# Linear attention in eight layers with a mixture of experts: the key path as one fused VectorE operation per half, the query factor made by GpSimd

## The edit

The key path was: mk = min(exp(k), 1) - 1, elu_k = max(k + bk, mk) over 512 columns, then kk = elu_k + 1 by halves with its sum over the columns. It becomes mk = min(exp(k), 1) and kk = max(k + (bk + 1), mk) by halves with its sum in the same operation; bk + 1 is made once a layer. mq moves ahead of it, so that mk, mq and kk all stand ahead of the second norm's normalizing. GpSimd's qq = elu_q + 1 becomes qk = (elu_q + 1) * Ksum by halves, for which it also waits for the key's sum, and the small kpos moves there. Ln is one operation over 512 columns where it was two with a scale. The pair ck, nck becomes nck alone.

```diff
--- before.py
+++ after.py
@@ -55,11 +55,11 @@
         vt = [sb(f"vt{c}", [P, G]) for c in range(CH)]
         ek, eq = sb("ek", [P, G]), sb("eq", [P, G])
         mk, mq = sb("mk", [P, G]), sb("mq", [P, G])
-        kk, qq, kv_full = sb("kk", [P, G]), sb("qq", [P, G]), sb("kv_full", [P, G])
+        kk, qk, kv_full = sb("kk", [P, G]), sb("qk", [P, G]), sb("kv_full", [P, G])
         lden, dd = sb("lden", [P, G]), sb("dd", [P, G])
-        elu_k_sb, elu_q_sb, kpos = sb("elu_k_sb", [P, G]), sb("elu_q_sb", [P, G]), sb("kpos", [P, HB])
+        bk1, elu_q_sb, kpos = sb("bk1", [P, 1]), sb("elu_q_sb", [P, G]), sb("kpos", [P, HB])
         ksum, kvsum, rk = sb("ksum", [P, HB]), sb("kvsum", [P, HB]), sb("rk", [P, HB])
-        ck, nck = sb("ck", [P, HB]), sb("nck", [P, HB])
+        nck = sb("nck", [P, HB])
         g1, y1, g2, y2 = sb("g1", [P, G]), sb("y1", [P, G]), sb("g2", [P, G]), sb("y2", [P, G])
         hid = sb("hid", [P, FJ, G])
         xh = {k: sb(f"xh{k}", [P, T, D]) for k in "BDF"}
@@ -70,8 +70,8 @@
                                    for name in ("dif", "sq", "dif2", "mean"))
         ve = {k: sb(f"ve{k}", [P, T]) for k in rows}
         rs = {k: sb(f"rs{k}", [P, T]) for k in rows}
-        ones = sb("ones", [P, G])
         c_eps, c_lneps, c_half = sb("c_eps", [P, 1]), sb("c_lneps", [P, 1]), sb("c_half", [P, T])
+        c_tiny = sb("c_tiny", [P, HB])
         ct, sct = sb("ct", [P, NB]), sb("sct", [P, NB])
         wmod = sb("wmod", [P, 6 * D])
         mod = sb("mod", [P, 6, NB])
@@ -126,9 +126,9 @@
         ga_parts = sem("ga_parts")
         k_mm, q_mm, v_mm = sem("k_mm"), sem("q_mm"), sem("v_mm")
         ek_ready, eq_ready = sem("ek_ready"), sem("eq_ready")
-        elu_k, elu_q, kpos_ready = sem("elu_k"), sem("elu_q"), sem("kpos_ready")
+        bk1_ready, elu_q, kpos_ready = sem("bk1_ready"), sem("elu_q"), sem("kpos_ready")
         mk_ready, k_ready, mq_ready, q_ready = sem("mk_ready"), sem("k_ready"), sem("mq_ready"), sem("q_ready")
-        rk_ready, kv_ready, ck_ready, nck_ready = sem("rk_ready"), sem("kv_ready"), sem("ck_ready"), sem("nck_ready")
+        rk_ready, kv_ready, nck_ready = sem("rk_ready"), sem("kv_ready"), sem("nck_ready")
         lden_ready, dd_ready, v_ready = sem("lden_ready"), sem("dd_ready"), sem("v_ready")
         wo_mm, g1_ready, y1_ready = sem("wo_mm"), sem("g1_ready"), sem("y1_ready")
         ff1_mm, h_ready, ff2_mm, g2_ready, y2_ready = (sem("ff1_mm"), sem("h_ready"), sem("ff2_mm"),
@@ -229,6 +229,7 @@
                     sp.dma_start(wqkv[:], w_qkv[l]).then_inc(ld["wqkv"], 16)
                     sp.wait_ge(kv_ready, CH * l)
                     sp.wait_ge(elu_q, CH * l)
+                    sp.wait_ge(bk1_ready, l)
                     sp.dma_start(va[:], v_a[l]).then_inc(ld["va"], 16)
                 if not first:
                     sp.wait_ge(wo_mm, CH * l)
@@ -312,7 +313,7 @@
                     if has(a - 3):
                         pe.wait_ge(h_ready, 4 * (a - 3) + 4)
                     elif has(a - 1):
-                        pe.wait_ge(elu_k, a)
+                        pe.wait_ge(k_ready, a)
                     nc.tensor.matmul(ps_k[:], wqkv[:, 0:P], xs[c][:], start=True, stop=True).then_inc(k_mm, 1)
                     if has(a - 1):
                         pe.wait_ge(elu_q, a)
@@ -346,7 +347,7 @@
                         if (c - 2) % CH == 0:
                             pe.wait_ge(ld["wf1"], 4 * f + 16)
                     if j == 3:
-                        pe.wait_ge(elu_k, a + 1 if has(a) else NI)
+                        pe.wait_ge(k_ready, a + 1 if has(a) else NI)
                         if not has(a):
                             pe.wait_ge(h_ready, 4 * f)
                     if j == 0:
@@ -612,11 +613,7 @@
                     nc.scalar.preload_act_table_set(LN_SET)
                 if has(b):
                     act.wait_ge(q_ready, b + 1)
-                    act.wait_ge(k_ready, b + 1)
-                    for h in range(HB):
-                        ln = nc.scalar.activation(half(lden, h), half(qq, h), ACT.Ln,
-                                                  bias=c_eps[:, 0:1], scale=ksum[:, h:h + 1])
-                    ln.then_inc(lden_ready, 1)
+                    nc.scalar.activation(lden[:], qk[:], ACT.Ln, bias=c_eps[:, 0:1]).then_inc(lden_ready, 1)
                     act.wait_ge(lden_ready, b + 1)
 
                     nc.scalar.activation(dd[:], lden[:], ACT.Exp, bias=c_lneps[:, 0:1], scale=-1.0).then_inc(dd_ready, 1)
@@ -712,10 +709,10 @@
 
         @block.gpsimd
         def _(pool):
-            nc.gpsimd.memset(ones[:], 1.0).then_inc(consts_set, 1)
             nc.gpsimd.memset(c_half[:], -0.5).then_inc(consts_set, 1)
             nc.gpsimd.memset(c_eps[:], EPS_Z).then_inc(consts_set, 1)
             nc.gpsimd.memset(c_lneps[:], math.log(EPS_Z)).then_inc(consts_set, 1)
+            nc.gpsimd.memset(c_tiny[:], 1e-30).then_inc(consts_set, 1)
             pool.wait_ge(consts_set, 4)
 
             def rstd(k, n):
@@ -736,7 +733,12 @@
                     nc.gpsimd.tensor_tensor(y1[:], g1[:], xs[(c - 1) % CH][:], ALU.add).then_inc(y1_ready, 1)
                 if has(a):
                     pool.wait_ge(elu_q, a + 1)
-                    nc.gpsimd.tensor_tensor(qq[:], elu_q_sb[:], ones[:], ALU.add).then_inc(q_ready, 1)
+                    pool.wait_ge(k_ready, a + 1)
+                    nc.gpsimd.tensor_tensor(kpos[:], ksum[:], c_tiny[:], ALU.add).then_inc(kpos_ready, 1)
+                    for h in range(HB):
+                        qh = nc.gpsimd.tensor_scalar(half(qk, h), half(elu_q_sb, h), 1.0, ksum[:, h:h + 1],
+                                                     ALU.add, ALU.mult)
+                    qh.then_inc(q_ready, 1)
                 run(extra, "end")
                 if has(b):
                     rstd("B", b)
@@ -861,8 +863,8 @@
                     dve.wait_ge(nck_ready, b + 1)
                     dve.wait_ge(dd_ready, b + 1)
                     for h in range(HB):
-                        vv = nc.vector.tensor_scalar(half(vt[(c - 1) % CH], h), half(dd, h), nck[:, h:h + 1],
-                                                     ck[:, h:h + 1], ALU.mult, ALU.add)
+                        vv = nc.vector.tensor_scalar(half(vt[(c - 1) % CH], h), half(dd, h), 1.0,
+                                                     nck[:, h:h + 1], ALU.subtract, ALU.mult)
                     vv.then_inc(v_ready, 1)
                 run(extra, "before the last norm")
                 if has(d):
@@ -872,23 +874,25 @@
                     if c == 0:
                         dve.wait_ge(ld["va"], 16 * l + 16)
 
+                        nc.vector.tensor_scalar(bk1[:], va[:, 0:1], 1.0, None, ALU.add).then_inc(bk1_ready, 1)
+
                     dve.wait_ge(ek_ready, a + 1)
-                    nc.vector.tensor_scalar(mk[:], ek[:], 1.0, -1.0, ALU.min, ALU.add).then_inc(mk_ready, 1)
+                    nc.vector.tensor_scalar(mk[:], ek[:], 1.0, None, ALU.min).then_inc(mk_ready, 1)
+                    if c == 0:
+                        dve.wait_ge(bk1_ready, l + 1)
+                    dve.wait_ge(eq_ready, a + 1)
+                    nc.vector.tensor_scalar(mq[:], eq[:], 1.0, -1.0, ALU.min, ALU.add).then_inc(mq_ready, 1)
                     dve.wait_ge(mk_ready, a + 1)
-                    nc.vector.scalar_tensor_tensor(out=elu_k_sb[:], in0=ps_k[:], scalar=va[:, 0:1], in1=mk[:],
-                                                   op0=ALU.add, op1=ALU.max).then_inc(elu_k, 1)
+                    for h in range(HB):
+                        kh = nc.vector.scalar_tensor_tensor(out=half(kk, h), in0=half(ps_k, h), scalar=bk1[:, 0:1],
+                                                            in1=half(mk, h), op0=ALU.add, op1=ALU.max,
+                                                            accum_out=ksum[:, h:h + 1])
+                    kh.then_inc(k_ready, 1)
                 if has(d):
                     normalize("D", d, tiles(ps_d))
                 run(extra, "after the last norm")
                 if has(a):
 
-                    dve.wait_ge(eq_ready, a + 1)
-                    nc.vector.tensor_scalar(mq[:], eq[:], 1.0, -1.0, ALU.min, ALU.add).then_inc(mq_ready, 1)
-                    dve.wait_ge(elu_k, a + 1)
-                    for h in range(HB):
-                        kh = nc.vector.tensor_scalar(half(kk, h), half(elu_k_sb, h), 1.0, None, ALU.add, ALU.add,
-                                                     accum_out=ksum[:, h:h + 1])
-                    kh.then_inc(k_ready, 1)
                     dve.wait_ge(mq_ready, a + 1)
                     nc.vector.scalar_tensor_tensor(out=elu_q_sb[:], in0=ps_q[:], scalar=va[:, 1:2], in1=mq[:],
                                                    op0=ALU.add, op1=ALU.max).then_inc(elu_q, 1)
@@ -898,8 +902,6 @@
                 if has(a):
 
                     dve.wait_ge(k_ready, a + 1)
```

(7 more changed lines are left out.)

## The program it belongs to

```python
x: [8, 256, 128]
mod = (silu(c) @ wmod) -> sa, ca, ga, sb, cb, gb          # per batch row; |ga|, |gb| at least 0.25
h = layernorm(x) * (1 + ca) + sa
for each of 8 layers:                                      # L0_attn_ref
    Q = elu(x @ Wq + bq) + 1
    K = elu(x @ Wk + bk) + 1
    v = x @ Wv + bv
    KV   = sum over s of K * v
    Ksum = sum over s of K
    Z = 1 / (Q * Ksum + 1e-6)
    V = Q * KV * Z
    x = layernorm(gelu(V @ Wo + bo) + x) * ln1_s + ln1_b
    ff = gelu(gelu(x @ Wf1 + bf1) @ Wf2 + bf2)             # F = 512
    x = layernorm(ff + x) * ln2_s + ln2_b
x = x0 + ga * that
h = layernorm(x) * (1 + cb) + sb
x = x + gb * (shared expert + top-2 of 8 routed experts)(h)
```

## The kernel as it stood

| what | value |
|---|---|
| time, median of 3 runs | 579.0 us (578.59 to 581.25) |
| span of the profiled execution | 579.1 us |
| TensorE matmul / weight load | 528.0 us (91%) / 296.1 us (51%) |
| VectorE | 488.8 us (84%) |
| ScalarE | 392.8 us (68%) |
| GpSimd | 251.5 us (43%) |
| chain that ended last | DVE 42%, PE 25%, POOL 16%, issue 13% |
| mk, elu_k, mean of one (us 147 to 358) | 422 ns, 751 ns |
| qq on GpSimd, mean of one | 1,267 ns |

### Profiler output for the unedited kernel

How to read it: one execution, slowest core, us unless ns; L and a number is a source line. 1 busy time by engine, 2 the same in 40 slices (tenths; PEclk the granted TensorE clock), 3 DMA queues, 4 the chain that set the end, 5 groups by cost and what they waited for, 6 DMA issues and landing times.

```text
span 579.1 us, 7876 instructions
## 1 busy us (share of the span) xinstructions
PE 528.0 (91%) x1892; PEld 296.1 (51%) x1892; DVE 488.8 (84%) x1747; ACT 392.8 (68%) x564; POOL 251.5 (43%) x217
## 2 busy tenths in 40 slices
PE   3789999999999999899999999989978999999997
PEld 2345445555555554555555555545545334766664
DVE  5759998999999999999999999998997666988764
ACT  2657777777777777777777777777765635464641
POOL 2234454444444445444444444444443233555542
PEclk9989999999999999999999999999998999999999
DMA  8100010001000000100010000001000000000000
GB/s 254 51 0 16 5 38 0 14 5 36 14 5 9 28 14 5 36 0 14 5 36 14 5 18 18 14 5 36 1 1 1 0 2 1 0 19 2 18 13 25
DMA packets 15909, 11.21 MB, mean 19 GB/s; under 512 B 8188, under 2 KB 13692, under 8 KB 15892
## 3 DMA queue, kind: packets, MB, share of 16 engines
q1 hardware_dynamic: 15316, 10.42, 6.5%
q10 hardware_dynamic: 576, 0.60, 0.3%
HBM read 9.96 MB, written 1.05 MB: 19 GB/s over the span
## 4 chain that ended last, share of the span: by engine, by line
DVE 42%; PE 25%; POOL 16%; issue 13%; DMA 1%; ACT 1%; DVEq 0%; POOLq 0%; SPq 0%
DVE xhD L817 7%; POOL rsD L723 6%; DVE xhB L817 5%; POOL rsB L723 5%; PE bank L283 5%; DVE mq L886 4%; DVE kk L889 4%; POOL qq L739 3%; DVE elu_q_sb L893 3%; DVE stD L794 3%; DVE x L857 3%; PE bank L465 3%; PE bank L467 3%; DVE vt L864 3%; DVE stB L794 2%
## 5 line engine op out<-in xcount | busy, mean ns | idle before, releaser
L368 PE MATMUL bank<-hid,wf 128*128 128x512 f32 x256 | 125.6, 592 | 0.0
L723 POOL TENSOR_TENSOR rsD<-veD,c_half 128x4 f32<-128x4 f32 x32 | 38.6, 1205 | 134.0 <-DVE veD L807 134.0
L359 PE MATMUL bank<-x,wf 128*128 128x512 f32 x192 | 94.1, 599 | 0.0
L635 ACT ACTIVATE hid<-bank,vbf 128x512 f32<-128x512 f32 x128 | 81.0, 689 | 7.8 <-PE bank L359 3.9
L368 PEld LDWEIGHTS bank<-hid,wf 128*128 128x128 f32 x256 | 46.0, 190 | 46.0 <-issue 29.9
L739 POOL TENSOR_TENSOR qq<-elu_q_sb,ones 128x512 f32<-128x512 f32 x32 | 40.5, 1267 | 53.8 <-DVE elu_q_sb L893 53.8
L736 POOL TENSOR_TENSOR y<-g,xs 128x512 f32<-128x512 f32 x32 | 40.8, 1276 | 36.5 <-ACT g L641 36.5
L684 ACT ACTIVATE sg<-bank 128x512 f32<-128x512 f32 x40 | 23.9, 598 | 46.8 <-PE bank L469 35.0
L359 PEld LDWEIGHTS bank<-x,wf 128*128 128x128 f32 x192 | 37.3, 194 | 33.3 <-issue 24.7
L784 POOL TENSOR_TENSOR sc_lo<-sc,sc_hi 128x512 fp32r<-128x512 f32 x28 | 36.4, 1302 | 39.6 <-ACT sc_hi L692 36.2
L817 DVE TENSOR_SCALAR xhD<-bank,meanD,rsD 128x128 f32<-128x128 f32 x128 | 43.8, 404 | 8.3 <-POOL rsD L723 8.3
(11 more groups left out here) (149 smaller groups left out, 1195.4 us busy)
## 6 DMA issues: line engine op xcount, KB each, us to landing
wf<-in_w_f SPq DMA_DIRECT2D x16, 256.0 KB, 2.6
wu<-in_w_unit SPq DMA_DIRECT2D x10, 192.0 KB
wqkv<-in_w_qkv SPq DMA_DIRECT2D x7, 192.0 KB, 2.3
x<-in_x SPq DMA_DIRECT2D x4, 256.0 KB, 6.8
out<-ot SPq DMA_DIRECT2D x4, 256.0 KB, 2.7
wo<-in_w_o SPq DMA_DIRECT2D x8, 64.0 KB, 1.8
wmod<-in_w_mod ACTq DMA_DIRECT2D x1, 384.0 KB, 3.8
vln<-in_v_ln SPq DMA_DIRECT2D x16, 1.0 KB, 1.7
```

Of the source, the lines that this page charges most:

```text
L359: mm = nc.tensor.matmul(ps_ff[j][:], wf1[:, j * P:(j + 1) * P], x2[(c - 2) % CH][:], start=True, stop=True)
L368: mm = nc.tensor.matmul(ps_f0[:], wf2[:, j, :], hid[:, j, :], start=(j == 0), stop=(j == FJ - 1))
L635: nc.scalar.activation(hid[:, j, :], ps_ff[j][:], ACT.Gelu_apprx_tanh, bias=vbf1[:, j:j + 1]).then_inc(h_ready, 1)
L723: nc.gpsimd.tensor_tensor(rs[buf(k, n)][:], ve[buf(k, n)][:], c_half[:], ALU.pow).then_inc(rstd_ready[k], 1)
```

## Expected

TensorE and VectorE were taken to limit the 13.18 us stage together, TensorE's 0.84 us idle time capping the gain. Of it 0.45 us in each of 32 stages gives 14.4 us, so 564.5 us, range 555 to 577.

## Timing with the edit

Faster: a run takes 4.8% less time than it did.

The changed kernel takes 550.59 us (549.64 to 552.4), against 578.8 us: the ratio is 0.9517, 95% interval 0.9483 to 0.955. That is 28.2 us less, where 14.4 us had been forecast. Nearly all of it is saved in the layer loop: GpSimd's last power for the first norm starts 28.79 us earlier than before (the profiled executions span 579.1 and 550.4 us).

The account below looks back on a forecast made before the run.

Parts of the forecast that it names:

- That VectorE and GpSimd made TensorE idle before: Layer loop: TensorE idles about 0.84 us a stage, nearly all before the first norm's transposes, waiting for VectorE's ring through GpSimd's power.
- That 0.84 us of idle time a stage was the most to be gained: Layer loop, stage of 13.18 us: no gain can exceed TensorE's idle time of about 0.84 us a stage.
- That only 0.45 of the 0.84 us would be gained: Layer loop: of TensorE's 0.84 us idle time a stage, 0.45 us is gained, 14.4 us over 32 stages.
- The two waits that were forecast against the gain: Layer loop: last FF1 product waits 0.5 to 1 us later; second norm starts 0.25 to 0.65 us later.
- The last FF1 product's wait for the whole key step: TensorE bank wait: the last FF1 product waits for the whole key step, 0.5 to 1 us later than elu_k.
- The second norm's delay: VectorE: with mq at 0.4 to 0.8 us ahead of it, the second norm starts 0.25 to 0.65 us later.
- That moving mq and kk takes 1.50 us out of the ring: VectorE, between second norm and elu_q: mq (0.82 us) and kk (0.68 us) go, 1.50 us in all.
- GpSimd's query step: GpSimd's q step, two one-input halves and a tiny sum: 0.8 to 1.3 us against 1.27 us.
- the way to slower: GpSimd's q halves cost 2.7 us together, delaying difB and first norm's power 1.4 us a stage: about 595 us; slower 0.09.

## Afterwards

### Why the direction was right and the size was half

**The main cause.** Before, each of the 32 stages was set by a ring of waits: second norm, mq, kk and elu_q on VectorE, the first norm's statistics with a small operation (difB) behind them that GpSimd's q step held back, GpSimd's power, first norm, TensorE's transposes, and on to the next second norm. The change moved mq and kk out of the stretch between the second norm and elu_q, to the place ahead of the second norm, beside GpSimd's power for it. With that order alone, no operation fused, the kernel took 560.7 us against 578.7 us. With the order and GpSimd's query part, still nothing fused, it took 549.6 us, and the full change took 550.6 us. So the order and the query part make the gain of 28 us, and fusing the key step adds nothing that can be measured: the 0.56 us of VectorE work that it saves each stage (44.07 against 46.48 us busy in 53 us) only turns up as a longer wait of the first norm's statistics for TensorE, 0.86 us instead of 0.20 us. How the gain of the order splits between moving mq and moving kk was not tried.

**That VectorE and GpSimd made TensorE idle before: right.** A value product added to each stage of the kernel before, 0.43 us of TensorE work, left the time at 577.5 against 577.4 us. The same product in the changed kernel cost 0.29 of its 0.43 us per stage. That also gives TensorE's own work: 12.55 us, the stage with the added product, less 0.43 us is 12.12 us, so that the changed stage of 12.26 us is within 0.14 us of it. What remains is a wait for the first norm: its transposes start 0.52 us after the value product instead of 0.43 us, and take 0.66 us instead of 0.60 us.

**That 0.84 us of idle time a stage was the most to be gained: too small, a step that failed.** The figure was the span less the busy time of TensorE's row. The stage became 0.92 us shorter (13.18 to 12.26 us), and against 12.12 us of work it had 1.06 us of idle time. In the kernel before, a half value product started at 204.66 us and the transposes behind it at 206.10 us, 1.44 us later, where the product alone takes 0.43 us: 1.01 us of gap, of which the row showed 0.85 us, because it draws the product until 0.16 us after its successor could have begun. The transposes themselves took 0.66 us instead of 0.60 us, which is the rest of the 1.06 us. The Trainium skill, Perfetto Trace Analysis, section "Tensor Engine Instruction (MATMUL, LD_WEIGHTS)", says that TensorE's end times are estimated and not observed. By that rule, the trace agrees: a product drawn 0.59 us long is followed by the next one after 0.43 us.

**That only 0.45 of the 0.84 us would be gained: the step that failed most.** This is the term that set the forecast (32 stages of 0.45 us are 14.4 us; 579.0 less that is 564.6 us, and 564.5 us was written). It had no sum behind it: the ring was put 0.85 to 1.25 us shorter, and the term at half of the idle time. The measured term is 0.92 us. The two waits that were forecast against the gain stayed inside slack that the traces show:

- The last FF1 product's wait for the whole key step. Counted in a plain stage from the start of x, VectorE's operation on the first norm's transposes, VectorE finished the key step at 4.54 to 4.58 us, where elu_k had been done at 4.31 us: about 0.25 us later, not 0.5 to 1 us. Before, TensorE's last FF1 product began 0.72 us after elu_k's end, so it took this in.
- The second norm's delay, forecast at 0.25 to 0.65 us. Counted from x in a plain stage, it starts at 4.46 to 4.50 us, where it started at 4.50 us: no later. mk, mq and the fused key step take 0.34 + 0.34 + 0.81 = 1.49 us there, start to start; mk and elu_k took 1.2 us with 0.2 us of waiting behind them, and vt, ahead of them, became 0.12 us shorter. Without the fusing the second norm did start 0.6 us later, at 5.11 us, and the stage still stayed 12.26 us. So the stretch between the second norm and elu_q lost its whole 1.50 us with nothing given back, and TensorE's own work became the limit.

**That moving mq and kk takes 1.50 us out of the ring: right in its sum, but its meaning was missed.** mq's 0.82 us, start to start, was 0.34 us of its own work, as its new place shows; the rest it was held by GpSimd's residual sum, which ran beside it. Where mq stayed and only the query part was changed, it began 0.12 us earlier against that sum and took 1.02 instead of 0.90 us, still until the sum had ended. Shortening VectorE elsewhere could not get round that; taking mq away from beside the sum could.

**GpSimd's query step: right in size, and worth more than it seemed.** It takes 0.20 + 0.94 = 1.14 us (forecast 0.8 to 1.3 us) against 1.27 us, and the 2.7 us of the way to slower did not happen. Alone, the query part brought 7 us (571.6 us). Missing from the changed kernel, it cost 8 us (558.5 against 550.6 us), and that through ScalarE, which the prediction left out: two Ln of 1.09 us together instead of one of 0.72 us delay the first GELU of the stage, and once TensorE has no other idle time it waits for it, 0.26 us a stage more. Without the fusing, on top of the order alone, the query part was worth 11 us (560.7 to 549.6 us); there the stretched difB had come back too.

**Still open.** What moving mq and moving kk bring apart. Why GpSimd's sums hold mq and difB while its power doesn't hold mq. How the 8 us that the query part is worth in the changed kernel splits between Ln and the rest of the query part was read from the trace's waits and not tried by a run of the single Ln.

### What to carry to other kernels

Find the ring of waits that sets the stage, and ask of each operation in it whether it could stand where VectorE waits anyway; in this kernel moving two operations, with nothing fused, brought 18 of the 28 us, and fusing the key step added nothing that could be measured. Count TensorE's room from start to start of its instructions against the pace of an unhindered one, and prove it with an added product: here it cost nothing where there was 1.06 us of room, and 0.29 of its 0.43 us where there was 0.14 us. Don't halve a computed room for fear of new waits; look up the slack of each of them in the trace.

### What the runs showed of the hardware that was not expected

- A VectorE operation that works in SBUF alone can last until GpSimd's running operation ends: 0.42 us became 0.90 us and 1.02 us for 128x512, and 0.17 us became 0.53 us for 128x4. The second was tiny and still stretched threefold. It depends on GpSimd's operation: mq, started during GpSimd's power of 128x4 (1.2 to 1.3 us), took 0.42 us.
- GpSimd took 0.94 us for (a + 1) * s over two halves of 128x256 with a factor per partition, less than the 1.27 us of one sum of two 128x512 tensors.
- TensorE's row can read 53.00 of 53.00 us busy and still hold 0.14 us of waiting in every stage of 12.26 us.
